# Pipelining the last part of a graph kernel's second block, and moving three columns of row gathers from GpSimd to ScalarE

**Profile.** One profiled execution on the slowest core, in us unless ns is written; L12 is line 12 of the kernel. 1 busy time (PEld: TensorE's weight loads), 2 busy tenths in 40 slices (PEclk: granted clock), 3 DMA queues, 4 the chain that ended last, 5 costly groups with the idle time before them and its releaser, 6 DMA issues.

```text
span 725.5 us, 10314 instructions
## 1 busy us (share of the span) xinstructions
PE 306.9 (42%) x1873; PEld 248.8 (34%) x1873; DVE 494.6 (68%) x798; ACT 182.8 (25%) x278; POOL 547.1 (75%) x577
## 2 busy tenths in 40 slices
PE   0055258649543738383837271545112111113720
PEld 0055247448433636363626251433011111112610
DVE  6844588898968787878787574474875666766540
ACT  1212132232315242424242322132112121131110
POOL 6777777777777777777777777777777777777776
PEclk9986569789766978687969695767555555555555
DMA  5996552342314141414131211100000000000000
GB/s 81 280 185 106 129 131 67 76 126 45 97 14 126 16 126 15 127 15 126 16 98 15 70 18 38 15 13 8 9 9 10 14 14 12 13 13 13 14 13 11
DMA packets 28259, 42.17 MB, mean 58 GB/s; under 512 B 15419, under 2 KB 24686, under 8 KB 24938
## 3 DMA queue, kind: packets, MB, share of 16 engines
q10 hardware_dynamic: 5465, 22.80, 10.6%
q0 software_dynamic: 18272, 8.83, 8.6%
q1 hardware_dynamic: 4457, 9.88, 6.6%
HBM read 26.06 MB, written 16.04 MB: 58 GB/s over the span
## 4 chain that ended last, share of the span: by engine, by line
POOL 75%; issue 24%; DMA 0%; POOLq 0%
POOL ends L605 50%; POOL out_dram L664 25%; DMA src_idx<-in_src_dram 0%; POOLq L688 0%; POOLq L617 0%; POOLq L618 0%; POOLq L659 0%; POOLq L661 0%; POOLq L679 0%; POOLq L653 0%
## 5 line engine op out<-in xcount | busy, mean ns | idle before, releaser
L605 POOL DMA_INDIRECT ends<-in_x_dram,dst_idx x195 | 185.0, 949 | 59.4 <-issue 59.4
L664 POOL DMA_INDIRECT out_dram<-ends,scat_idx x186 | 181.4, 975 | 56.7 <-issue 56.7
L605 POOL DMA_INDIRECT ends<-in_x_dram,src_idx x188 | 178.0, 947 | 59.2 <-issue 57.0
L932 PE MATMUL ps_te<-ident,xce 128*128 128x128 f32 x98 | 27.5, 435 | 146.7 <-DVE xce L1258 131.2
L911 PE MATMUL ps_om<-w_blocks,htm 128*125 128x128 f32 x400 | 75.7, 316 | 0.0
L957 PE MATMUL ps_te<-ident,ends 128*128 128x128 f32 x49 | 15.7, 394 | 131.9 <-ACT ends L796 126.9
L1221 DVE TENSOR_TENSOR xm<-ps_om,xm 125x512 f32<-125x512 f32 x50 | 33.5, 687 | 54.6 <-PE ps_om L911 54.5
L932 PEld LDWEIGHTS ps_te<-ident,xce 128*128 128x128 f32 x98 | 17.5, 217 | 153.9 <-DVE xce L1258 133.6
L911 PEld LDWEIGHTS ps_om<-w_blocks,htm 128*125 128x125 f32 x400 | 64.6, 204 | 0.0
L898 PE MATMUL ps_tm<-ident,xcm 125*128 125x125 f32 x200 | 36.1, 310 | 60.2 <-DVE xcm L1213 49.2
L957 PEld LDWEIGHTS ps_te<-ident,ends 128*128 128x128 f32 x49 | 7.3, 189 | 136.0 <-ACT ends L796 129.4
(11 more groups left out here) (215 smaller groups left out, 825.2 us busy)
## 6 DMA issues: line engine op xcount, KB each, us to landing
ends<-in_x_dram SPq DMA_DIRECT2D x976, 0.1 KB
out_dram<-ends SPq DMA_DIRECT2D x808, 0.1 KB
out_dram<-xm ACTq DMA_DIRECT2D x12, 896.0 KB
xm<-in_x_dram ACTq DMA_DIRECT2D x9, 896.0 KB
out_dram<-ends ACTq DMA_DIRECT2D x384, 0.1 KB
ends<-in_x_dram,dst_idx POOLq DMA_INDIRECT x195, 2.4
ends<-in_x_dram,src_idx POOLq DMA_INDIRECT x188, 2.4
out_dram<-ends,scat_idx POOLq DMA_INDIRECT x186, 2.1
```

What stands on the lines that cost most here:

```text
L605: nc.gpsimd.indirect_dma_start(ends[:, side, j, :], None, x, bass.IndirectOffsetOnAxis(ap=idx[:, j:j + 1], axis=0)).then_inc(done, 16)
L664: nc.gpsimd.indirect_dma_start(out, bass.IndirectOffsetOnAxis(ap=idx, axis=0), of, None, bounds_check=largest, oob_is_err=False).then_inc( ...
L932: t = nc.tensor.transpose(ps_te[:, o * EP:(o + 1) * EP], flat(xce[:, side, c + a * G:c + (a + 1) * G, :]), ident[0:EP, 0:EP])
```

**Old kernel.**

| | before |
|---|---|
| median of 3 runs | 726.92 us (726.88 to 728.28) |
| profiled execution | 727.16 us, its span 725.5 us |
| GpSimd (POOL) busy | 547.1 us, 75% |
| VectorE (DVE) busy | 494.6 us, 68% |
| TensorE (PE) busy | 306.9 us, 42% |
| ScalarE (ACT) busy | 182.8 us, 25% |
| chain that ended last | POOL 75%, issue 24% |

**Computes.**

```python
h = jnp.maximum(_layernorm(x), 0.0)
feat_src = (h @ W2s + b2s).reshape(n, H, F)
feat_dst = (h @ W2d + b2d).reshape(n, H, F)
en = feat_src[src]
ev = feat_dst[dst]
e = jnp.sum(leaky_relu(en + ev, 0.2) * attn, axis=-1, keepdims=True)
m = segment_max(e, dst)
ee = jnp.exp(e - m[dst])
alpha = ee / jnp.maximum(segment_sum(ee, dst)[dst], 1e-9)
msg = softmax(en * r_feat * alpha, axis=-1)
g_sum = jnp.sum(segment_sum(msg, dst), axis=1)
out = x + (h + g_sum) @ W1 + b1
```

**Change tried.** Five things change. GpSimd no longer fetches the src rows of columns 186 to 188; ScalarE fetches these 384 rows one by one, 14 after each edge group's square and 6 after each relu of a node unit. In a step of the main loop ScalarE does the first block's flags and exp ahead of the edge group's square root, not behind it. In the second block's last part VectorE starts the next group's weights before it closes the current one, and ScalarE spreads its row stores around that. The 12 columns of such a group go through transposes, W1 and the last add in one piece, where they went in pieces of 8 and 4, and GpSimd waits once per group. The indices of rows fetched one by one come straight from src and dst into one partition and are scaled there by VectorE in one instruction; before, VectorE scaled them across partitions and ScalarE took them through DRAM.

The core of the diff (left out: the same joining of pieces on TensorE, SyncE's own indices, and the order of the store indices):

```diff
+    FETCHED = 3
+    FETCHED0 = SINGLE0 - FETCHED
     AT_ONCE = 32
+    AT_FETCHED = 2 * SHORT + EP * SINGLE
...
-            single = SINGLE if g == NG - 1 else 0
+            single = max(0, c0 + n - max(c0, FETCHED0))
...
+        def load_single(engine, src_of, dst_of, done):
+            def part(at, of, p0, p1, n, e, step):
+                engine.dma_start(single_idx[0:1, at:at + (p1 - p0) * n].rearrange("a (p c) -> a p c", c=n),
+                                 bass.AP(tensor=of.tensor, offset=of.offset + e, ap=[[0, 1], [step, p1 - p0], [1, n]]),
+                                 allow_slow_non_contiguous=True).then_inc(done, 16)
+
+            part(0, src_of, 0, SHORT, 1, EDGE0[1], CB)
+            part(SHORT, dst_of, 0, SHORT, 1, EDGE0[1], CB)
+            last = EDGE0[1] + CB - SINGLE
+            part(2 * SHORT, src_of, 0, SHORT, SINGLE, last, CB)
+            part(2 * SHORT + SHORT * SINGLE, src_of, SHORT, EP, SINGLE, last + SHORT * CB - 1, CB - 1)
+            last -= FETCHED
+            part(AT_FETCHED, src_of, 0, SHORT, FETCHED, last, CB)
+            part(AT_FETCHED + SHORT * FETCHED, src_of, SHORT, EP, FETCHED, last + SHORT * CB - 1, CB - 1)
...
-                    if j == SHORT_COL or side == 0 and j >= SINGLE0:
+                    if j == SHORT_COL or side == 0 and j >= FETCHED0:
...
-                for i, (c, m) in enumerate(UNITS3[t]):
-                    pool.wait_ge(s_row, FIRST3[t] + i + 1)
-                    for j in range(max(c0 + c, POOL0), c0 + c + m):
-                        if j == SHORT_COL:
-                            continue
-                        store_rows(scat_idx[:, j:j + 1], base[:, j, :], s_scat[t])
-                        scattered[t] += 1
+                pool.wait_ge(s_row, t + 1)
+                for j in range(max(c0, POOL0), c0 + n):
+                    if j == SHORT_COL:
+                        continue
+                    store_rows(scat_idx[:, j:j + 1], base[:, j, :], s_scat[t])
+                    scattered[t] += 1
...
+            load_single(act, src, dst, s_single_idx)
...
-            act.wait_ge(s_far, 4)
-            act.dma_start(src_single[0:2 * SHORT, :].rearrange("(p c) w -> p (c w)", c=2), src_far[0:SHORT, 0:2]).then_inc(s_single_idx, 16)
-            act.dma_start(src_single[2 * SHORT:2 * SHORT + EP * SINGLE, :].rearrange("(p c) w -> p (c w)", c=SINGLE), src_far[:, 2:2 + SINGLE]
-                          ).then_inc(s_single_idx, 16)
-            act.wait_ge(s_single_idx, 32)
-            act.dma_start(single_idx[:], src_single.rearrange("(a p) w -> a (p w)", a=1)).then_inc(s_single_idx, 16)
             act.wait_ge(s_const, 1)
...
+            def node_relu(m, fetch=0):
                 u0, n = CHUNKS[m]
                 for u in range(u0, u0 + n):
                     act.wait_ge(s_tm, u + 1)
                     if u > 1:
                         act.wait_ge(s_om, u - 1)
                     nc.scalar.activation(htm[u % 2][:], ps_tm[:, 0:4 * PN], ACT.Relu).then_inc(s_htm, 1)
+                    if fetch:
+                        fetch_some(fetch)
...
-            def third_exp(t, between=iter(())):
-                k, _ = block_of(t)
+            def third_flags(t):
                 c0, n = GROUPS3[t]
                 if t > 1:
                     act.wait_ge(s_run, t - 1)
@@ -784,48 +803,73 @@
                     f_by_c(cont_f[t % 2][:], n),
                     cont_in[:, c0:c0 + n].rearrange("p (a c) -> p a c", a=1).to_broadcast([EP, F, n]),
                     ACT.Copy).then_inc(s_contf, 1)
-                next(between, None)
+
+            def third_exp(t):
+                k, _ = block_of(t)
                 act.wait_ge(s_z, t + 1)
                 nc.scalar.activation(z[k], z[k], ACT.Exp).then_inc(s_ez, 1)
 
-            def third_rows(t):
+            def third_turn(t):
                 k, u = block_of(t)
                 act.wait_ge(s_run, t + 1)
                 if t > 1:
-                    act.wait_ge(s_tu, FIRST3[t - 1])
+                    act.wait_ge(s_tu, t - 1)
                 nc.scalar.activation(run_t[k][u % 2], run_of[k][u % 2].rearrange("p f c -> p c f"), ACT.Copy).then_inc(s_runt, 1)
-                for i, (c, m) in enumerate(UNITS3[t]):
-                    q = FIRST3[t] + i
-                    act.wait_ge(s_tu, q + 1)
-                    if q:
-                        act.wait_ge(s_ou, q)
-                    nc.scalar.activation(ut[:, 0:m // G * EP], ps_te[:, 0:m // G * EP], ACT.Copy).then_inc(s_ut, 1)
+
+            def third_rows(t):
+                n = GROUPS3[t][1] // G * EP
+                act.wait_ge(s_tu, t + 1)
+                if t:
+                    act.wait_ge(s_ou, t)
+                nc.scalar.activation(ut[:, 0:n], ps_te[:, 0:n], ACT.Copy).then_inc(s_ut, 1)
...
+            def rows_fetched():
+                act.wait_ge(s_far, 2)
+                for e0 in range(0, EP * FETCHED, AT_ONCE):
+                    e1 = min(e0 + AT_ONCE, EP * FETCHED)
+                    _, nodes = nc.values_load_multi_w_load_instructions(
+                        single_idx[0:1, AT_FETCHED + e0:AT_FETCHED + e1], engines=[mybir.EngineType.Activation],
+                        min_val=0, max_val=(N - 1) * ROW_BYTES, skip_runtime_bounds_check_because="src has nodes of x")
+                    for e, v in enumerate(nodes, e0):
+                        p, j = e // FETCHED, FETCHED0 + e % FETCHED
+                        act.dma_start(ends[p:p + 1, 0, j, :].bitcast(u8), x_bytes[ds(v, ROW_BYTES)]).then_inc(s_fetched, 16)
+                        yield
+
+            fetched = rows_fetched()
+
+            def fetch_some(n):
+                for _ in range(n):
+                    next(fetched, None)
...
                 act.wait_ge(s_ecent, g + 1)
                 nc.scalar.activation(sqe[:, :, 0:n, :], xce[:, :, 0:n, :], ACT.Square).then_inc(s_esq, 1)
+                fetch_some(14 if g < NG - 3 else EP * FETCHED)
+                if t is not None:
+                    third_flags(t)
+                    third_exp(t)
                 act.wait_ge(s_evar, g + 1)
                 nc.scalar.activation(stde[:, 0:2 * n], vare[:, 0:2 * n], ACT.Sqrt, scale=1.0 / F, bias=eps[0:EP, :]).then_inc(s_estd, 1)
                 if m < M:
                     node_store(m - 1)
                     node_square(m)
-                if t is not None:
-                    third_exp(t)
...
                     edge_small(g, i)
                 if t is not None:
+                    third_turn(t)
                     third_rows(t)
                 if g == GA - 1:
                     softmax_exp(0)
                 if m < M:
-                    node_relu(m)
+                    node_relu(m, 6)
...
-            stored = rows_stored()
-            next(stored)
-            next(stored)
+            store_some(32)
             softmax_exp(1)
             act.wait_ge(s_between, 2)
             nc.scalar.activation(state[:, 2:3], state[:, 2:3], ACT.Exp).then_inc(s_between, 1)
             border_er = flat(er[:, 0:CA, :])
+            third_flags(T0[1])
+            third_exp(T0[1])
             for t in range(T0[1], NG3):
-                if t == BORDER[1]:
+                if t == BORDER[0]:
                     act.wait_ge(s_bz, 1)
                     nc.scalar.activation(border_er, border_er, ACT.Exp).then_inc(s_bexp, 1)
-                third_exp(t, stored)
-                next(stored, None)
+                else:
+                    store_some(24)
+                third_turn(t)
+                store_some(2)
                 third_rows(t)
+                if t + 1 < NG3:
+                    third_flags(t + 1)
+                    store_some(6)
+                    third_exp(t + 1)
             for _ in stored:
                 pass
-            act.wait_ge(s_act_scat, 16 * EP * ASTORED)
+            act.wait_ge(s_act_scat, 16 * (STORE_ROWS - (AT_ACT)))
...
-            dve.wait_ge(s_src[1], 16 * IDX_DMAS[1])
+
+            dve.wait_ge(s_single_idx, 16 * SINGLE_DMAS)
             V.memset(ends[:, :, SHORT_COL, :], 0.0).then_inc(s_far, 1)
-            V.tensor_scalar(src_far[:, 2:2 + SINGLE], src_idx[:, SINGLE0:C], float(ROW_BYTES), None, ALU.mult).then_inc(s_far, 1)
-            V.tensor_scalar(src_far[:, 0:1], src_idx[:, SHORT_COL:SHORT_COL + 1], float(ROW_BYTES), None, ALU.mult).then_inc(s_far, 1)
-            V.tensor_scalar(src_far[:, 1:2], dst_ext[:, EXT0[1] + 1:EXT0[1] + 2], float(ROW_BYTES), None, ALU.mult).then_inc(s_far, 1)
+            V.tensor_scalar(single_idx[:], single_idx[:], float(ROW_BYTES), None, ALU.mult).then_inc(s_far, 1)
...
+                if c0 + n > FETCHED0:
+                    dve.wait_ge(s_fetched, 16 * EP * FETCHED)
...
-                for i, (c, m) in enumerate(UNITS3[t]):
-                    dve.wait_ge(s_ou, FIRST3[t] + i + 1)
-                    o = flat(base[:, c0 + c:c0 + c + m, :])
-                    V.tensor_tensor(o, ps_b[0:EP, 0:m * F], o, ALU.add).then_inc(s_row, 1)
```

(93 more changed lines are left out.)

**Forecast.** GpSimd's back-to-back fetches and stores were taken to bound the kernel end to end; three fetches fewer at 1.25 us gave 726.9 - 3.8 = 723.1 us, with ScalarE's additions absorbed. The range was 722.2 to 727.5 us.

**Effect.** About level: a run takes 0.3% more time than it did.

The changed kernel takes 729.79 us (median of 6 runs, 729.02 to 730.52), the kernel before 727.25 us beside it (6 runs, 726.88 to 728.34): a ratio of 1.003, with a 95% interval of 1.002 to 1.004. It is slower by 2.5 us. The profiled execution has a span of 727.9 us, against 725.5 us before.

What follows compares the result with a forecast made beforehand.

Steps and rivals of the forecast that it cites:

- the sum of GpSimd's path: GpSimd's fetches and stores, one after another: three fetches fewer at 1.25 us each take 3.8 us off the kernel.
- The step that failed: VectorE in the edge groups: ScalarE's added work reaches it with 1 to 2 us per group, 10 to 20 us in all.
- waits for gathers: VectorE's three waits for gathers, 21.7 us, expected to absorb the delay that reaches it from ScalarE.
- about 5 us ahead of the stores: Between finished rows and stores: about 5 us more slack, expected to help absorb VectorE's delay.
- The second step: Second block's last group: its 12 stores begin 5.8 us after its rows are finished; 3.8 us would be used up.
- Pipelining: Second block's last part: pipelining removes no store of GpSimd and is worth something only as slack.
- The way to the other side: Fetches delay VectorE 35 us in all, GpSimd waits some 8 us at its first stores, about 731 us; slower: 0.17.
- where I had reckoned 115: ScalarE's queue: 384 fetch issues at 0.30 us are 115 us, some 11 us in each of ten edge groups.

**Why the prediction was wrong.**

I forecast 723.1 us with a chance of 0.72 of a gain; the change made the kernel 2.5 us slower.

**The main cause.** GpSimd, which sets the end, came to the second block's first rows at 553.25 us, and VectorE finished them only at 557.49 us. It waited 4.51 us there, against the usual 0.30, so 4.2 us were lost at one store, more than the 3.8 us of the three fetches that were taken from it. That is 4.2 of the 6.3 us by which the time missed the sum of GpSimd's path (729.79 against 727.25 - 3.75 = 723.5 us); the other 2 us are open, see below. VectorE was late because of two parts of the change together: ScalarE's 14 row fetches behind each edge group's square, and the exp with its two table loads moved ahead of the edge square root that follows. Either undone alone removes the wait: with only exp put back behind the square root the kernel took 723.28 us (ratio 0.9945 to the kernel before), with only the 14 fetches moved to another place on ScalarE 724.20 us (0.9949), and with only the fetches given back to GpSimd 726.80 us (0.9991), which is the old sum of GpSimd's path. In none of the three does GpSimd wait for rows.

**The sum of GpSimd's path was right.** I priced three fetches at 3 x 1.25 = 3.8 us. Where nothing was late, 3.8 to 4.4 us came off, by four kernels with three fetches fewer (727.67 - 723.28 = 4.4, 727.67 - 723.88 = 3.8, 728.25 - 724.20 = 4.1, 728.25 - 724.10 = 4.2; their intervals allow 2.1 to 5.4).

**The step that failed: what the change costs VectorE.** I estimated that ScalarE's fetches would cost it 1 to 2 us per group and 10 to 20 us in all, and let 21.7 us of waits for gathers and about 5 us ahead of the stores absorb it. The exp moved ahead of the edge square root had no term in my sum at all. Measured, VectorE lost 43.6 us: all 21.7 us of those waits, and a last edge group that starts 21.9 us later. With the fetches and the old order of exp it lost (504.5 - 493.7) + 21.7 = 32.5 us; with the new order and no fetches (495.8 - 493.7) - (24.3 - 21.7), about nothing; with both 11 us more than with the fetches alone. So the fetches alone cost well over my 20 us and were still absorbed (the second block's first rows were finished at 547.6 us, 5.0 us ahead of their store), and the 11 us of the order, which I had not counted, went past the slack.

I had costed the additions as amounts of ScalarE's time. What counts is what stands in a row ahead of the result that VectorE wants next. Ahead of the square root ScalarE had waited 3.5 us for VectorE's variance on average and 4.9 us at most (41.9 us in 12 groups in the kernel before); the 14 fetches (4.5 us, or 7.0 with a load of addresses among them) filled this pause or ran over it (with the old order of exp the variance still came last in one group only), and the exp, 0.6 us with 1.28 us of table load on either side of it, came on top: VectorE's waits for the square root went from 1.7 to 34.6 us, of which 11.4 are left with the old order of exp.

There was a second toll. VectorE's waits for TensorE's node products (ps_om) rose from 54.5 to 67.3 us, and they are 67.3 to 69.7 us in all four kernels with the fetches on ScalarE, 55.8 to 58.7 us in the three experiments without. TensorE in its turn waited longer for ScalarE's relus, each of which now has six fetches behind it: 15.2 + 6.7 us up to 560 us of the span, against 8.8. No kernel moved these six alone, so their share is argued and not shown.

That the wait for the square root was a matter of place is what the kernel with the 14 fetches moved ahead of ScalarE's copies of the scores shows: as many fetches, the same order of exp, 6.0 us of those waits, and 21.0 us lost by VectorE in place of 43.6.

The Trainium skill, "ScalarE: Activation LUTs", section "What ACT_TABLE_LOAD costs", gives about 1283 ns for a table load and about 1380 ns of drain with it. The trace agrees on the load (1.28 us) and shows no drain around it: an exp ends at 398.43 us, the load runs from 398.44 to 399.72, and the square root begins at 399.74.

**The second step: the slack at the stores was under-read, and still not enough.** I took 5.8 us, from the last group, for the slack of the whole second block. At its first rows it was 21.4 us (534.28 against 555.72 us). The true margin before GpSimd waits was thus some 21.7 + 21.4 - 3.8 = 39.3 us. VectorE lost 43.6 us up to the last edge group and 1.3 us from there to the first rows (41.9 against 40.6 us), 44.9 in all, 5.6 us too many. GpSimd was itself 1.6 us late by then (552.28 us at the store ahead, against 554.44 - 3.75 = 550.69), so it lost only 4.2. With my own 5 us of slack and the true loss I would have forecast a far longer wait; the two errors had opposite signs.

**Pipelining.** I said it removes no store and is only slack. That held, and it has two sides: it is slack at the end, where it was not short (the last rows came 6.0 us earlier than before, though the last edge group started 21.9 us later), and it costs at the start, where it was: the first rows come 41.9 us after the last edge group's start, against 40.6 before, and 43.1 us with nothing of the change but the pipelining and the indices (that kernel took 727.63 us, ratio 1.0003). With the old order of exp, the last part in sequence took 724.10 us (0.9942) and pipelined 723.28 us (0.9945), which cannot be told apart. The changed kernel with its own order of exp and the last part in sequence was not run; an estimate from these first rows is a wait shorter by 1.3 to 2.5 us, so pipelining alone does not make the 4.2.

**The way to the other side was named.** As the strongest rival I had a delay of 35 us from the fetches, a wait of some 8 us at the first stores and 731 us, and gave a slower kernel 0.17. The path is the one that was measured; the sizes are not. The delay was larger (43.6 us, 32.5 of it with the fetches alone) and the wait shorter (4.2 us), because the slack at the first rows was 21.4 us, and by the margin of 39.3 us above, an estimate, 35 us alone would not have made GpSimd wait.

**What stays open.** Three fetches less and a wait longer by 4.2 us make +0.4 us, but the profiled spans differ by 2.4 us. By GpSimd's rows 1.4 us of the rest lie before the first store (481.27 us, against 483.61 - 3.75 = 479.9), in fetches of 954 ns instead of 949; 0.5 us lies in its stores. Two kernels with three fetches fewer, one with 384 fetches on ScalarE and one in which nobody fetches the three columns, made their first store at 480.05 and 479.89 us, so the number of small DMAs does not explain it. Two more with 384 fetches made it at 479.70 and 480.78 us. Single profiles thus scatter by 1.1 us without any wait for rows, and the changed kernel's 481.27 us lies 0.5 us above the latest of them. Whether every run of the changed kernel has it wasn't measured; that its six times (729.02 to 730.52 us) all lie above the six of the kernel before (to 728.34 us) says that the loss as a whole is no scatter.

**What to carry to other kernels.**

Before work is moved into an engine's pauses, find for each pause what ends it and which engine wants the next result: in one group a pause of 4.9 us took 4.5 us of issues without holding up the square root behind them, and with an exp and two table loads behind the same issues VectorE waited 2.8 us. Take the pause's mean and not its longest case: it was 3.5 us here, and a run of issues that was now and then 7.0 us. Count the slack of an engine off the critical path at each place where the critical one meets it, first and last; here it was 21 us at the first meeting and 6 us at the last. An addition that is free by itself (the new order of exp here) can cost 11 us on top of another (the fetches): test them apart and together.

**What the runs showed of the hardware.**

- A row fetch of 128 bytes issued by ScalarE takes 0.31 us of its queue (6 in 1.86 us), and loading 32 addresses into registers about 2.5 us more (6 in 4.36 us): 384 fetches are, by this estimate, about 384 x 0.31 + 12 x 2.5 = 149 us, where I had reckoned 115. In the timeline of the changed kernel:

```profile
382.16 4.36 ACTq L865 DMA_DIRECT2D ends<-in_x_dram  x6
...
386.69 1.86 ACTq L865 DMA_DIRECT2D ends<-in_x_dram  x6
```

- GpSimd's fetches, both sides together, had means from 362.7 / 383 = 947 ns (fetches back on GpSimd) to 361.5 / 380 = 951 ns (the changed kernel) in single profiles. Over 380 fetches these 4 ns are some 1.6 us, more than one fetch is worth.
- The rows of the second block's first groups in the last part were 14.3 to 14.8 us apart in the kernel before, 13.3 to 13.8 us in sequence with the 12 columns in one piece in place of 8 and 4, and 11.9 to 12.4 us in the changed kernel.
